# Four stages of a decoder kernel: pairs of batch rows written out one by one in place of loops on the engines

**Profiler page.** One profiled execution on the slowest core, in us unless ns is written; L12 is line 12 of the kernel. 1 busy time (PEld: TensorE's weight loads), 2 busy tenths in 40 slices (PEclk: granted clock), 3 DMA queues, 4 the chain that ended last, 5 costly groups with the idle time before them and its releaser, 6 DMA issues. The chain is left out here.

```text
span 3597.4 us, 71075 instructions
## 1 busy us (share of the span) xinstructions
PE 3374.3 (94%) x25820; PEld 2369.4 (66%) x25821; DVE 1844.6 (51%) x5847; ACT 1665.4 (46%) x3507; POOL 1557.2 (43%) x2142
## 2 busy tenths in 40 slices
PE   8998899998999687999799999999999989999997
PEld 5664455555666474444467777777777678999986
DVE  4655666664788655566345544444555456111123
ACT  4664455554777405677355545545455521111111
POOL 1000444443677505555166666566556656000025
PEclk9999999999999888999999999999999999999999
DMA  9401111110000163000100000000000002899962
GB/s 280 191 0 27 45 35 39 39 27 13 11 19 18 31 191 77 19 19 14 37 14 8 7 8 13 8 8 14 8 8 8 1 26 81 310 327 325 325 206 81
DMA packets 111431, 262.50 MB, mean 73 GB/s; under 512 B 24003, under 2 KB 70240, under 8 KB 95840
## 3 DMA queue, kind: packets, MB, share of 16 engines
q1 hardware_dynamic: 90208, 224.70, 19.4%
q0 software_dynamic: 16384, 26.29, 2.6%
q10 hardware_dynamic: 4608, 8.39, 0.6%
HBM read 196.61 MB, written 62.65 MB: 72 GB/s over the span
## 5 line engine op out<-in xcount | busy, mean ns | idle before, releaser
L2421 POOL TENSOR_SCALAR wide_probs<-wide_probs,wide_inverse 100x361 f32<-100x361 f32 x512 | 605.1, 1194 | 0.1
L2688 ACT ACTIVATE wide_probs<-wide_probs,wide_least 100x361 f32<-100x361 f32 x512 | 300.9, 592 | 7.9 <-DVE wide_least L2785 7.9
L2785 DVE CUSTOM_DVE_ANT_0 wide_probs<-banks,wide_bias 100x361 f32<-100x361 f32 x512 | 251.6, 529 | 45.9 <-issue 40.7
L2473 PE MATMUL banks<-w_wide_v,wide_c 64*120 64x512 f32 (+1 forms) x1152 | 266.3, 591 | 0.9 <-DVE wide_v L2771 0.9
L2085 ACT ACTIVATE rot_h<-banks,w_rot_b 128x800 f32<-128x800 f32 x256 | 223.9, 924 | 87.0 <-PE banks L1959 82.9
L2467 PE MATMUL banks<-wide_c,w_wide_k 64*128 64x361 f32 x1536 | 257.4, 467 | 7.3 <-DMA wide_c<-in_ctxT 7.3
L2419 POOL TENSOR_TENSOR wide_hold_pool<-eps 100x1 f32<-100x1 f32 x256 | 49.8, 195 | 450.8 <-DVE wide_inverse L2791 450.8
L3229 ACT ACTIVATE tiles_hT<-banks 128x512 f32<-128x512 f32 x114 | 68.1, 597 | 349.4 <-PE banks L3145 349.4
L3145 PEld LDWEIGHTS banks<-tiles_xT,tiles_w 128*128 128x128 f32 x1824 | 215.0, 194 | 4.6 <-issue 1.8
L2500 PE MATMUL banks<-wide_kT,wide_qT 64*100 64x361 f32 x1024 | 209.2, 480 | 8.3 <-DVE wide_least L2785 6.6
L3145 PE MATMUL banks<-tiles_xT,tiles_w 128*128 128x128 f32 x1824 | 215.5, 277 | 1.2 <-DVE tiles_xT L3391 1.2
(11 more groups left out here) (465 smaller groups left out, 7659.1 us busy)
## 6 DMA issues: line engine op xcount, KB each, us to landing
tiles_w<-in_moe_w SPq DMA_DIRECT2D x114, 1024.0 KB, 5.0
slots<-zeros SPq DMA_DIRECT2D x58, 512.0 KB, 5.6
cross_c<-in_ctxT SPq DMA_DIRECT2D x32, 270.8 KB, 4.2
wide_c<-in_ctxT SPq DMA_DIRECT2D x32, 270.8 KB, 4.0
mix_kT<-slots SPq DMA_DIRECT2D x32, 256.0 KB, 4.1
slots<-mix_kT ACTq DMA_DIRECT2D x32, 256.0 KB, 3.9
tiles_rows<-slots SPq DMA_DIRECT2D x57, 128.0 KB, 4.6
slots<-tiles_out SPq DMA_DIRECT2D x57, 128.0 KB, 4.9
```

What stands on the lines that cost most here:

```text
L2421: last = nc.gpsimd.tensor_scalar(t.probs[:, i, j, :], t.probs[:, i, j, :], t.inverse[:, i, j:j + 1], None, ALU.mult)
L2473: last = nc.tensor.matmul(make_bank(unit, lane)[0:kw, :], t.c[rows_of(lane), of.buf, k, k0:k0 + kw], w.v[rows_of(lane), k, of.hf * BANK:(o ...
L2688: last = nc.scalar.activation(t.probs[:, i, j, :], t.probs[:, i, j, :], ACT.Exp, bias=t.least[:, i, j:j + 1], scale=-1.0, accum_out=t.rows ...
L2785: last = nc.vector.tensor_tensor_reduce(t.probs[:, i, j, :], scores(j), t.bias[:, :], -1.0, LARGEST, ALU.add, ALU.min, t.least[:, i, j:j + 1])
```

**Starting point.**

| what | before |
|---|---|
| median of three runs | 3605.34 us (3603.05 to 3609.37) |
| profiled execution | 3599.23 us, span 3597.4 us |
| TensorE matmuls busy | 3374.3 us, 94% of the span |
| VectorE, ScalarE, GpSimd busy | 1844.6, 1665.4, 1557.2 us (51%, 46%, 43%) |
| instructions in the profile | 71075 |
| instruction transfers (queues 8 and 14) | 231 packets, 3.12 MB |

**Task.**

```python
def reference(x, ctx_768, mask, ...):
    x = x + _L0_attn_ref(_layernorm(x), w_qkv, w_proj)          # causal, 16 heads of 16
    x = x + _L0_xattn_ref(ctx_768, _layernorm(x), mask, ...)    # keys: 361 of context + 100 of x; q and k normed by RMS; 4 heads of 64
    x = x + _L0_ffn_ref(_layernorm(x), ...)                     # rotary causal attention, layer norm, 2 of 8 experts
    x = x + _L1_attn_ref(_layernorm(x), ...)                    # tanh layers on q and k, rotation R of batch rows 0 to 7
    x = x + _L1_xattn_ref(_layernorm(x), ctx_768, ...)          # not touched
    x = x + _L1_ffn_ref(_layernorm(x), ...)                     # not touched
    return x
...
# in _L1_attn_ref the softmax has equal weights, so each row gets the mean of V
attn = jax.nn.softmax(s / s, axis=2)
out = jnp.einsum('bijh,bjhd->bihd', attn, V).reshape(Bn, Sn, Dn)
```

**Modification.** The three helpers lose their `Fori` loops and call `run` for every pair with Python integers, on every engine that uses them. Registers and the arithmetic on them go where `pair_at` or `pair_of` gets no integer. Other loops (the loads of the normed cross stage on SyncE, the expert tiles, the wide cross and the expert stages) stay.

```diff
@@ causal_phase: runs(eng, run)
             at = lambda k: pair_at(None, k, k) if 0 <= k < PAIRS else None
             window = lambda k: [at(k + j) for j in range(-3, 3)]
-            for k in range(-1, 4):
-                run(*window(k))
-            with eng.Fori(0, (PAIRS - 4) // TURNS - 1) as turn_:
-                some = [pair_at(eng, eng.snap(turn_ * TURNS + (1 + k)), 1 + k) for k in range(TURNS + 5)]
-                for k in range(TURNS):
-                    run(*some[k:k + 6])
-            for k in range(PAIRS - 3, PAIRS + 3):
+            for k in range(-1, PAIRS + 3):
                 run(*window(k))
@@ normed_cross_phase: pairs(eng, run)
-            some = [pair_at(None, k, k) for k in range(3)]
-            run(None, *some)
-            with eng.Fori(0, PAIRS // TURNS - 1) as turn_:
-                here = [pair_at(eng, eng.snap(turn_ * TURNS + k) if k else eng.snap(turn_ * TURNS), k, turn_) for k in range(TURNS + 3)]
-                for k in range(1, TURNS + 1):
-                    run(here[k - 1], here[k], here[k + 1], here[k + 2])
-            ends = [pair_at(None, k, k) for k in range(PAIRS - 4, PAIRS)] + [None, None]
-            for k in range(1, 4):
-                run(ends[k - 1], ends[k], ends[k + 1], ends[k + 2])
+            every = [None] + [pair_at(None, k, k) for k in range(PAIRS)] + [None, None]
+            for k in range(1, PAIRS + 1):
+                run(every[k - 1], every[k], every[k + 1], every[k + 2])
@@ rotation_phase: pairs(eng, run)
-            some = [(k % SETS, *pair_of(None, k)) for k in range(TURNED + 5)]
-            run(None, *some[0:4])
-            for k in range(1, TURNED + 2):
-                run(*some[k - 1:k + 4])
-            with eng.Fori((TURNED + 2) // SETS, PAIRS // SETS - 2) as two:
-                here = [((k - 1) % SETS, *pair_of(eng, eng.snap(two * SETS + (k - 1)), two, (k - 1) // SETS + 1)) for k in range(SETS + 4)]
-                for k in range(1, SETS + 1):
-                    run(*here[k - 1:k + 4])
-            ends = [((PAIRS + k) % SETS, *pair_of(None, PAIRS + k)) for k in range(-5, 0)] + [None] * 3
-            for k in range(1, 5):
-                run(*ends[k - 1:k + 4])
+            every = [None] + [(k % SETS, *pair_of(None, k)) for k in range(PAIRS)] + [None] * 3
+            for k in range(PAIRS):
+                run(*every[k:k + 5])
```

**Outcome.** New time over old: 0.9980, so close to no change.

The kernel with the pairs written out takes 3596.47 us (median of 20 runs, 3588.58 to 3603.79) against 3603.96 us for the kernel before (20 runs, 3595.62 to 3609.95): a ratio of 0.9980, interval 0.9971 to 0.9989, that is 7.5 us or 0.2% less. The profiled execution took 3595.61 us, its span is 3593.8 us.

What follows compares the result with a forecast made beforehand. TensorE was taken to bound the kernel, busy for 94% of the span. Savings of 2.85 + 0.4 + 0.4 = 3.65 us of 3605.3 gave a forecast of 3602 us, range 3591 to 3614 us.

Steps and rivals of the forecast that it cites:

- The first causal stage gains nothing: First causal stage: five steps holding loop entry and first turn take 18.88 us each, so the loop shows no cost.
- the mis-sized term: Cross stage: TensorE's one wait per pair is 0.30 us at both ends; 0.1 us allowed per turn, 0.4 us saved.
- The rotation stage: Rotation stage: nine steps holding the loop's entry, turns and exit fall from 199.23 to 196.38 us, saving 2.85 us.
- The step that failed: Rotation stage: each of the nine steps, once written out, takes 21.82 us like the step between the last written pairs.
- The second causal stage: Second causal stage: as much allowed as for the cross stage, 0.4 us saved.
- Straight code that makes engines wait for instructions: 36 pairs leaving loops: a 1.25 us stop every third time, 15 us, giving 3617 us; slower by over 0.2%: chance 0.14.

**Why the prediction was right in direction and range, and where its terms missed.**

The forecast was 3602 us (3591 to 3614), a gain of 3.65 us by its sum: 0.4 in the cross stage, 0.4 in the second causal stage, 2.85 in the rotation stage, nothing in the first causal stage. Measured were 3596.47 us against 3603.96, 7.5 us (interval 4.0 to 10.5). That is 0.21%, just over the 0.2% that the prediction's sum did not reach; when both kernels were measured once more it was 6.7 us, 0.18%.

**Main cause.** In three of the four stages the loops delay operations that TensorE waits for: in the cross stage by register sums for row numbers and waits inside every pair, in the rotation and the second causal stage at the turns. The step on TensorE, from one matmul to the same matmul of the next pair, shows it in every profile: twelve steps of the cross stage take 367.25 us written out in place of 369.3 to 369.4, nine of the rotation stage 197.4 to 197.7 in place of 199.2 to 199.5, twelve of the second causal stage 252.3 in place of 252.8 to 253.9. From the profile before to the one after that is 2.10 + 1.78 + 0.49 = 4.4 us. TensorE executes the same 25820 matmuls.

That the sum of 3.65 us comes near these 4.4 is in part luck: the cross stage was put 1.7 us too low and the rotation stage 1.07 too high.

**The first causal stage gains nothing: right.** Five steps take 94.41 us written out and 94.42 with the loop's entry and a turn in them. With the loop put back in this stage alone, in the kernel after, the time at equal granted clock moved by 0.7 us, less than can be told apart. VectorE's queue held 75 register and branch instructions there, and none of their time reached TensorE.

**The cross stage: the mis-sized term.** The prediction put 0.1 us on each of four turns, 0.4 us; measured are 2.10 us. It looked at TensorE's wait, 0.30 us in every pair, and for a stop at the turn, and did not set the 30.78 us of a looped step against the 30.60 us of a written one, which the trace before also had at the end of the stage. The loss is not at the turns. It lies in each of the twelve steps, 2.10 / 12 = 0.18 us, and most of it in VectorE's queue: with VectorE's loop alone written out the twelve steps took 367.78 us, with VectorE's loop alone kept 368.77. In a looped pair VectorE's addition to a row of `x`, whose number comes from registers, starts 0.21 us after the start of the operation ahead of it, in the written pair 0.08 us after; TensorE's load of the keys behind it stands 0.18 us in the looped pairs and 0.05 in the written ones, but for the first (0.11). The rest is TensorE's own: in seven of the twelve looped pairs a load with a register operation before it stands 0.90 us in place of 0.83. With VectorE's loop alone written out only the first of these two waits went, with VectorE's loop alone kept only the second, so the cause is shown here: 1.5 us behind VectorE's sums and 0.5 behind TensorE's make 2.0 of the 2.10 us. In the cross stage of the kernel before the trace holds 112 register and branch instructions on VectorE (76 + 32 + 4, 6.5 us together) and 48 on TensorE (2.3 us); in the kernel after there are none on either.

The Trainium skill, page "Advanced Engine Details and Errata", section "Sequencer Loop", says that other engine instructions can be read and queued while a control instruction executes. By that, register work would be free as long as the engine has something to do. The trace agrees for the first causal stage (18.88 us per pair either way) and shows the limit in the cross stage: VectorE's two register instructions run during the operation of 0.16 us ahead of them, but the row that needs their sum starts 0.05 us after that operation has ended.

**The rotation stage: right in kind, too large.** The prediction took all nine steps down to the 21.82 us of the last pairs, 2.85 us; 1.78 came. The stop at a turn that the prediction looked for is there: TensorE waits 0.74, 1.16 and 0.90 us in the looped stage, once in each turn, and nowhere longer than 0.24 us within the nine steps of the written one. Which engine's branch makes it is open: with ScalarE's loop alone written out the nine steps took 201.66 us, on another chip. Between 1564.0 and 1669.8 us the trace holds no instruction transfer, so the second and third of these waits were not for code on its way. The step that failed is the written step put at 21.82 us: in the kernel after seven of the nine take 21.92 to 21.99, 1.07 us in all. The difference stands before TensorE's load of `rot_y`, whose last norm comes from GpSimd behind the pair's four gathers: the load waits 0.76 to 0.83 us in these pairs and 0.65 in the others. With 1.41 us per pair taken out of GpSimd's queue it waited 0.65 us in every pair; but the nine steps then took 199.26 us, as ScalarE's squares came late, so what the step would be without this wait is not shown.

**The second causal stage: right.** 0.4 us were allowed, 0.5 came against the profile before, and up to 1.6 against other looped runs. In the profile before, 0.42 of it stand in the two steps behind the first and second turn.

**Straight code that makes engines wait for instructions: did not happen.** The strongest way to the other side had been a stop of 1.25 us in every third newly written pair, 15 us. The transfers of instructions grew from 231 to 288 packets, the one stop of 1.25 us stayed where it was, and no second one came in the 36 pairs that left a loop.

**What the steps do not hold.** 7.5 - 4.4 = 3.1 us of the first difference are in no step of the four stages. When both kernels were measured once more the means differed by 7.0 us, of which 1.3 go with a higher mean granted clock of those runs (0.97375 against 0.97318, at 2.3 us per 0.001), which leaves 5.7 us, with a standard error of about 1 us. The three parts of the change written out alone gave 0.4, 0.9 and 1.5 us at equal clock, 2.8 in all, with an error of about 2 us. So 4.4 us are shown, the times at equal clock lie on both sides of that, and a part outside the steps is neither shown nor excluded. Whether the change itself has a part in the higher clock is open; the kernel after with only the first causal stage looped had 0.97233.

**What to carry to other kernels.**

A loop on the engines is judged by the length of its whole step against that of a written pair in the same stage, not only by stops at its turns. Here both kinds of loss were there: register sums inside every pair, in the queue of the engine that needs the row number (cross stage), and a wait at each turn (rotation stage). Where an engine hands the busiest one its next operand, the sums can cost time (0.18 us per pair in the cross stage) or none (first causal stage). Writing out only VectorE's program gave three quarters of the cross stage's gain (1.57 of 2.10 us).

**What the runs showed of the hardware that was not expected.**

- ScalarE's squares of the rotation stage can start late in pairs in which GpSimd issues gathers. In the kernel after they start 0.65 us after the operation before them, pair after pair, with gathers or without (also at 1695.56 us, behind the last gather):

```profile
1585.65 0.59 ACT L2073 ACTIVATE rot_squares<-banks,rot_b 128x400 f32<-128x400 f32 x1 [0.65 <-PE banks L1953]
...
1607.64 0.59 ACT L2073 ACTIVATE rot_squares<-banks,rot_b 128x400 f32<-128x400 f32 x1 [0.65 <-issue]
```

  With GpSimd's addition of a shift left out of the kernel after, 1.41 us per pair, the same squares start 1.00 and 1.49 us after it, in turn, though all loops are gone there too:

```profile
1588.75 0.59 ACT L2070 ACTIVATE rot_squares<-banks,rot_b 128x400 f32<-128x400 f32 x1 [1.00 <-PE banks L1950]
...
1611.32 0.59 ACT L2070 ACTIVATE rot_squares<-banks,rot_b 128x400 f32<-128x400 f32 x1 [1.49 <-PE banks L1950]
```

  In the last two pairs of that run, which issue no gather, it is 0.65 us again. The cause was not found.
- A difference of 0.2% hides behind the granted clock: runs of one kernel between 0.969 and 0.976 differ by some 15 us (23 runs of the kernel before on one chip: 3601.35 to 3615.71 us), three times what the steps of this change give. The steps between two operations of the same program repeat to 0.1 us in the cross stage in all profiles of one form, and settle what the times can't.
